# A graph layer pair on 6250 nodes: three stages joined into one program per engine, counts built two batches at a time

**Profiler page.** One profiled execution on the slowest core, in us unless ns is written; L12 is line 12 of the kernel. 1 busy time (PEld: TensorE's weight loads), 2 busy tenths in 40 slices (PEclk: granted clock), 3 DMA queues, 4 the chain that ended last, 5 costly groups with the idle time before them and its releaser, 6 DMA issues. The chain is left out here.

```text
span 2566.4 us, 47084 instructions
## 1 busy us (share of the span) xinstructions
PE 2417.1 (94%) x16097; PEld 1971.0 (77%) x16097; DVE 1934.5 (75%) x3196; ACT 1328.1 (52%) x2239; POOL 575.2 (22%) x629
## 2 busy tenths in 40 slices
PE   3899979999999999969999999699999999999996
PEld 2577657777777777745666666499999999999996
DVE  5788856666666666636777776599989898989896
ACT  4233338888888888833444444355343334333432
POOL 4699960000000000014444433000101010101010
PEclk6999989999999999989999999899999999999998
DMA  3111102322232232251122110467454645454643
GB/s 96 41 45 47 45 19 107 126 118 108 111 132 108 108 124 120 108 183 51 58 73 72 62 40 30 112 139 135 89 122 94 120 88 122 91 117 90 123 93 71
DMA packets 406001, 240.00 MB, mean 94 GB/s; under 512 B 326288, under 2 KB 397584, under 8 KB 399568
## 3 DMA queue, kind: packets, MB, share of 16 engines
q1 hardware_dynamic: 397536, 228.12, 32.3%
q10 hardware_dynamic: 7056, 6.43, 0.7%
q0 software_dynamic: 1248, 3.41, 0.5%
HBM read 48.38 MB, written 110.84 MB: 62 GB/s over the span
## 5 line engine op out<-in xcount | busy, mean ns | idle before, releaser
L1806 PE MATMUL d_acc<-d_rows_high,d_weights_high 128*128 128x258 f32 x2401 | 683.8, 285 | 6.1 <-DVE d_weights_low L1682 6.1
L1807 PE MATMUL d_acc<-d_rows_low,d_weights_high 128*128 128x258 f32 x2401 | 679.5, 283 | 0.0
L1808 PE MATMUL d_acc<-d_rows_high,d_weights_low 128*128 128x258 f32 x2401 | 679.2, 283 | 0.0
L1436 PE MATMUL b_pagg<-x_parts,b_counts 128*128 128x512 f32 x2401 | 657.1, 410 | 0.5 <-ACT b_counts L1477 0.5
L1756 ACT CAST d_weights_high<-d_weights 128x896 fp32r<-128x896 f32 x343 | 323.3, 944 | 502.9 <-PE d_acc L1808 292.7
L1436 PEld LDWEIGHTS b_pagg<-x_parts,b_counts 128*128 128x128 f32 x2401 | 424.3, 190 | 74.4 <-ACT b_counts L1477 1.1
L1806 PEld LDWEIGHTS d_acc<-d_rows_high,d_weights_high 128*128 128x128 f32 x2401 | 456.1, 190 | 10.2 <-DVE d_weights_low L1682 6.0
L1807 PEld LDWEIGHTS d_acc<-d_rows_low,d_weights_high 128*128 128x128 f32 x2401 | 456.2, 190 | 2.2 <-issue 2.2
L1808 PEld LDWEIGHTS d_acc<-d_rows_high,d_weights_low 128*128 128x128 f32 x2401 | 455.9, 190 | 0.0
L1121 DVE TENSOR_TENSOR b_lo_hot<-b_nodes,b_ends 128x1024 bf16<-128x1024 f16 x392 | 270.8, 691 | 212.0 <-PE b_pcounts L1447 211.6
L1682 DVE TENSOR_TENSOR d_weights_low<-d_weights,d_weights_high 128x896 fp32r<-128x896 f32 x343 | 372.5, 1086 | 54.3 <-ACT d_weights_high L1756 52.8
(11 more groups left out here) (163 smaller groups left out, 2794.3 us busy)
## 6 DMA issues: line engine op xcount, KB each, us to landing
edge_counts<-b_counts SPq DMA_DIRECT2D x49, 1568.0 KB, 5.2
node_table<-u_table SPq DMA_DIRECT2D x7, 903.0 KB, 4.9
qx<-in_x SPq DMA_DIRECT2D x49, 128.0 KB, 2.0
x_table<-x_tile ACTq DMA_DIRECT2D x49, 128.0 KB, 1.7
agg<-b_sums SPq DMA_DIRECT2D x49, 128.0 KB, 4.5
u_x<-x_table SPq DMA_DIRECT2D x7, 896.0 KB, 5.1
u_agg<-agg SPq DMA_DIRECT2D x7, 896.0 KB, 7.3
u_x<-in_x SPq DMA_DIRECT2D x7, 896.0 KB, 5.1
```

Of the source, the lines that this page charges most:

```text
L1436: last = nc.tensor.matmul(pagg[:, o, :], ca[:, o, hi, :], x1_parts[:, hi].rearrange("p m d -> p (m d)"), start=(hi == 0), stop=(hi == TILE ...
L1806: nc.tensor.matmul(acc[:, r, 0:HT], a, high[:, t, :], start=(t == 0), stop=False)
L1807: nc.tensor.matmul(acc[:, r, 0:HT], a, low[:, t, :], start=False, stop=False)
L1808: return nc.tensor.matmul(acc[:, r, 0:HT], b, high[:, t, :], start=False, stop=(t == TILES - 1))
```

**Starting point.**

| what | before |
| --- | --- |
| median of 3 runs | 2567.03 us (2564.61 to 2567.15) |
| profiled execution | 2568.14 us |
| its span, first to last instruction | 2566.4 us |
| TensorE busy | 2417.1 us (94%) |
| VectorE, ScalarE, POOL busy | 1934.5, 1328.1, 575.2 us |
| mean granted TensorE clock | 0.967 |
| DMA | 240.00 MB, 94 GB/s |

**Reference program.**

```python
# layer 0
x1 = attention over the 8 heads of each node (no edges)        # 6250 x 256
attn_out = segment_sum(x1[dst] * x1[src], dst)                 # = x1 * (A @ x1)
h = layernorm(x + attn_out @ O_w + O_b, ln1)
h = layernorm(h + relu(h @ f1_w + f1_b) @ f2_w + f2_b, ln2)
gi, gh = h @ gru_w_ih + gru_b_ih, h @ gru_w_hh + gru_b_hh      # reset, update and new gate
x = layernorm(x + gru(h))
# layer 1
h = x @ W;  s = h @ a[:256];  t = h @ a[256:]
e = exp(-leaky_relu(s[src] + t[dst], 0.2))
out = layernorm(x + relu(segment_sum(e * h[dst], src) / segment_sum(e, src)))
```

**Change tried.**

- Counting, update and last stage return a program per engine, and one block runs the three one behind the other. There is no barrier and no clear between them. Three semaphores stand in for the barriers: `over` (the last sums are there), `st_kept` (s and t are kept) and `flagged` (the flag is set).
- SP issues the first weights, then the rows of the update's group 0, inside the last step of counting. f1 and its bias join the first loads with a semaphore of their own, `ffn_in`; the wait for the rest moves from f1 to f2. Some tiles are placed so that an early load meets no living one: `whh`, `a` and `junk` live in tiles that later hold gates.
- SP loads the tables of groups 0 and 1 and the first seven tiles of counts in the update's group 1, behind the table's second store.
- TensorE adds up behind every second batch, 12 matmuls at a time.
- The diagonals and ones are gone: a spread is four fp32 matmuls of a column of s, broadcast, with the identity. Spreads 0 and 1 and their exps stand ahead of the flag. Around t = 0 and 1 of the first group, the low parts and two rounded rows change places.
- `prepare_edges` is a stage of its own, with its own border and 23 clears. The three joined stages share semaphores where they can, and 115 are cleared at the end.

The core of the diff, indentation left out of it:

```diff
@@ Kit.stage() uses @@
-        with kit.stage() as edges:
-            prepare_edges(nc, edges, c, a["dst"], a["pairs"])
-            parts = edges.sb("x1_parts", [P, TILES, 2, D], F32R)
-            with edges.stage() as k:
-                attention_rows(nc, k, c, w, a["x"], x1, parts)
-            with edges.stage() as k:
-                count_and_sum(nc, k, c, parts, a["dst"], a["src"], x1, agg, counts)
-            update_rows(nc, k, c, UpdateWeights(k, w), a["x"], x1, agg, xmid, table)
-        with kit.stage() as k:
-            weigh_and_sum(nc, k, c, a["src"], a["dst"], table, counts, sums, xmid, out)
+                prepare_edges(nc, k, memory, c, a["dst"], a["pairs"])
+            parts = memory.sb("x1_parts", [P, TILES, 2, D], F32R)
+            with kit.stage() as k:
+                attention_rows(nc, k, c, w, a["x"], x1, parts)
...
+                    @block.tensor
+                    def _(pe):
+                        counting["tensor"](pe)
+                        updating["tensor"](pe)
+                        weighing["tensor"](pe)
@@ count_and_sum, TensorE @@
-                            if use:
-                                for hi in range(EACH * b, EACH * b + EACH):
+                        if use and b % 2 == 1:
+                            for hi in range(EACH * (b - 1), EACH * (b + 1)):
                                     use_source_tile(hi)
@@ count_and_sum, SP, behind the loop @@
+                sp.wait_ge(ends_ready, TILES)
+                prefetch["weights"](sp)
+                sp.wait_ge(kept, BATCHES * TILES)
+                sp.wait_ge(summed, TILES - 1)
+                for o in range(2):
+                    sp.wait_ge(sums_stored[o], 16 * QUAD)
+                prefetch["rows"](sp)
                     sp.wait_ge(sums_ready[0], (TILES + 1) // 2)
                     sp.dma_start(agg[(TILES - 1) * P:TILES * P, :], sums[:, 0, :]).then_inc(sums_stored[0], 16)
@@ count_and_sum, VectorE, at its end @@
+                dve.wait_ge(sums_ready[0], (TILES + 1) // 2)
+                nc.vector.memset(walk.rank[:], 0.0).then_inc(over, 1)
@@ UpdateWeights @@
+        sp.dma_start(self.f1[:], split_rows(self.w["f1_w"])).then_inc(self.ffn_in, 16)
...
-        for name, dst in (("f1_w", self.f1[:]), ("f2_w", self.f2[:]), ("gru_w_hh", self.whh[:]), ("L1_W", self.w1[:, :, 0:D]),
+        for name, dst in (("f2_w", self.f2[:]), ("gru_w_hh", self.whh), ("L1_W", self.w1[:, :, 0:D]),
@@ update_rows, TensorE @@
                         if (g, n) == (0, 0):
-                            pe.wait_ge(weights.rest_in, weights.REST)
+                        pe.wait_ge(weights.ffn_in, weights.FFN)
...
+                    if (g, n) == (0, 0):
+                        pe.wait_ge(weights.rest_in, weights.REST)
                         rows_matmul(g, what, n, gT, weights.f2, FC, D, f2_summed)
@@ update_rows, SP @@
+                if g == 1:
+                    sp.wait_ge(table_stored, 16 * 2)
+                    flag = sp.value_load(c["flag"][0:1, 0:1], min_val=0, max_val=1)
+                    with sp.If(flag == 0):
+                        prefetch["tables"](sp)
@@ weigh_and_sum @@
-                    def diagonals(q):
...
-                        for t in range(q * per, min(TILES, (q + 1) * per)):
-                            last = nc.vector.tensor_scalar(diag[:, q % 2, t % per * P:(t % per + 1) * P], c["ident"][:],
-                                                           c["st"][:, t, 0:1], None, ALU.mult)
...
-                        nc.tensor.matmul(acc[:, GROUP, 0:at.stop - at.start], ones[:], diag[:, q % 2, 0:at.stop - at.start],
-                                         start=True, stop=True).then_inc(spread, 1)
+            for t in range(q * per, min(TILES, (q + 1) * per)):
+                col = t % per * P
+                last = nc.tensor.matmul(acc[:, GROUP, col:col + P], c["st"][:, t, 0:1].broadcast_to([P, P]), c["ident"][:],
+                                        start=True, stop=True)
+            last.then_inc(spread, 1)
...
+        def scalar(act):
+            act.wait_ge(st_kept, GROUPS)
                     nc.scalar.activation(t_cap[:], c["st"][:, :, 1], ACT.Exp, scale=1.0 - ALPHA).then_inc(exp_t, 1)
...
+                keep_spread(act, q)
+            act.wait_ge(flagged, 1)
```

More of the change, by code:

```diff
@@ L503, in ps @@
             return tmp.enter_context(nc.psum_tensor(name, shape, F32))
[L505 to L506 removed]
+        weights = UpdateWeights(nc, kit, tmp, w)
         at, xb, h1, hb, h2 = (sb(f"u_{s}", [P, GROUP, D]) for s in ("attn", "x_plus_bias", "h1", "h1_plus_bias", "h2"))
@@ new lines, in tensor @@
+                elif what == "xmid":
+                    pe.wait_ge(xm_ready, upto(g, n))
+                    turn(g, what, n, xm)
+                else:
+                    pe.wait_ge(evacuated["xmid"], upto(g, n))
+                    rows_matmul(g, what, n, xmT, weights.w1, KC, HT, table_summed)
+            pe.wait_ge(evacuated["xmid"], upto(GROUPS - 1, GROUP - 1))
+            pe.wait_ge(st_largest, 1)
+            nc.tensor.matmul(tp[0:1, 0, 0:P], ends[:, 2:3], c["ident"][:], start=True, stop=True).then_inc(st_turned, 1)
@@ L1488, in weigh_and_sum, with sync, step @@
-def weigh_and_sum(nc, kit, c, src, dst, table, counts, sums, xmid, out):
+        def sync(sp):
+            flag = sp.value_load(c["flag"][0:1, 0:1], min_val=0, max_val=1)
+            with sp.If(flag == 0):
+                def step(s, k, i, build, use):
+                    if use:
+                        o = 1 - k
+                        rows = bass.ds((s - 1) * P, P)
+                        sp.wait_ge(kept, BATCHES * s)
+                        sp.dma_start(counts[rows, :], c16[:, o].rearrange("p t w -> p (t w)")).then_inc(c16_stored[o], 16)
+                    if older(s, k, i):
+                        rows, n = older(s, k, i)
+                        sp.wait_ge(sums_ready[k], n + 1)
+                        sp.dma_start(agg[rows, :], sums[:, k, :]).then_inc(sums_stored[k], 16)
+                steps(sp, step)
+                sp.wait_ge(ends_ready, TILES)
[5 more added lines that the diff above has]
+                prefetch["rows"](sp)
+                sp.wait_ge(sums_ready[0], (TILES + 1) // 2)
+                sp.dma_start(agg[(TILES - 1) * P:TILES * P, :], sums[:, 0, :]).then_inc(sums_stored[0], 16)
+                for o in range(2):
+                    sp.wait_ge(c16_stored[o], 16 * ((TILES + 1 - o) // 2))
+                    sp.wait_ge(sums_stored[o], 16 * ((TILES + 1 - o) // 2))
+            with sp.Else():
+                edge_walk_sync(nc, sp, walk, dst, src, agg)
+                sp.wait_ge(over, 1)
+                prefetch["weights"](sp)
+                prefetch["rows"](sp)
@@ new lines, in scalar, with step @@
+        def scalar(act):
+            flag = act.value_load(c["flag"][0:1, 0:1], min_val=0, max_val=1)
+            with act.If(flag == 0):
+                def step(s, k, i, build, use):
+                    o = 1 - k
+                    for b in range(BATCHES if build else 0):
+                        act.wait_ge(built, BATCHES * s + b + 1)
+                        if b == 0 and use:
+                            act.wait_ge(summed, s - 1)
+                            act.wait_ge(c16_stored[k], 16 * (i + 1 - k))
+                        counted = pcnt[:, b % 2, :, 0:KEYS].rearrange("p j (t w) -> p t j w", w=WINDOW)
+                        rows = slice(b * BATCH * WINDOW, (b + 1) * BATCH * WINDOW)
+                        nc.scalar.copy(ca[:, k, :, rows].rearrange("p t (j w) -> p t j w", w=WINDOW), counted)
+                        nc.scalar.copy(c16[:, k, :, rows].rearrange("p t (j w) -> p t j w", w=WINDOW), counted).then_inc(kept, 1)
+                    if use:
+                        act.wait_ge(summed, s)
+                        act.wait_ge(sums_stored[o], 16 * i)
+                        nc.scalar.copy(sums[:, o, :], pagg[:, o, 0:D]).then_inc(half_kept, 1)
+                steps(act, step)
+            with act.Else():
+                edge_walk_scalar(nc, act, walk)
@@ L1490, in weigh_and_sum @@
+        return {"sync": sync, "tensor": tensor, "scalar": scalar, "gpsimd": gpsimd, "vector": vector, "walk": walk}
+def weigh_and_sum(nc, kit, c, src, dst, table, counts, sums, xmid, out, st_kept, flagged, norm_sems, first_walk, prefetch):
     cols = GROUP * P
```

1402 lines of the change are left out of this document (703 added, 699 removed).

**After the run.** Faster: a run takes 1.4% less time than it did.

| what | before | changed |
| --- | --- | --- |
| median | 2567.09 us (4 runs, 2564.61 to 2568.88) | 2528.57 us (4 runs, 2527.65 to 2531.71) |
| ratio | | 0.9856, 95% interval 0.9842 to 0.9870 |
| profiled execution, its span | 2568.14, 2566.4 us | 2528.87, 2527.2 us |

What follows compares the result with a forecast made beforehand. TensorE was taken as the bound in counting and the last stage, with other time at stage borders; terms of -12.7, -20, -12, +0.5, +1.9 and +3.5 sum to -38.8, giving 2528 us, range 2516 to 2551 before a 2 us cut.

Steps and rivals of the forecast that it cites:

- Counting: Counting stage: pairing batches leaves out 192 switches from counts to sums at 0.066 us each, -12.7 us.
- Border after counting: From the last counting matmuls to f2: earlier loads and split waits shorten the way, -20 us, range -15 to -24.
- The multiplication: Border after counting: agg's earlier load lets the multiplication start at about 1128 instead of 1135.73, -8 us.
- O: Border after counting: O no longer waits for the norms and starts some 1.7 us behind the multiplication instead of 7.8, -6.
- f1's -6: Border after counting: f1 waits for its own two loads alone, so its idle time of 6.04 us goes, -6.
- Border before the last stage: From flag to first product: spreads and exps run ahead, tables lie there already, -12 us, range -9 to -14.
- Diagonals: First group of the last stage: dropping VectorE's diagonals leaves TensorE, the bound, unchanged; 0 to +1 us, taken as +0.5.
- Clears: Semaphore clears: +1.9 us for the edges' own border and +3.5 for 145 instead of 90 at the end.
- (a): Rival for the counting stage: pairing batches gives nothing, 2541 us; chance 0.14.
- (b): Rival after counting: early loads queue or f2 waits for the rest, half the border's gain stays out, 2538 us; chance 0.10.
- (c): Rival in counting: with pairs TensorE waits for ScalarE's copies, slower, 2586 us at 0.3 a pair; chance 0.06.
- (d): Rival in the last stage's first group: VectorE was the bound, the diagonals' 8.1 us come off too, 2520 us; chance 0.12.

Runs made afterwards that it cites:

- e1: The changed kernel with sums behind every batch again instead of every second: 2544.67 us, ratio 0.9914.
- e3: The kernel before with sums behind pairs of batches and nothing else: 2550.29 us, ratio 0.9936.
- e7: The changed kernel with VectorE writing the diagonals again in the first group, into a tile nothing reads: 2528.65 us, ratio 0.9851.
- e8: The changed kernel with the tables of groups 0 and 1 and the first seven tiles of counts loaded behind the flag again: 2536.13 us, ratio 0.9880.
- e4: The changed kernel with the loads of x1 and agg for group 1 ahead of the rest of the weights: 2521.72 us, ratio 0.9833.
- e9: The changed kernel with the first f1 matmul waiting for the rest of the weights again: 2528.30 us, ratio 0.9850.
- e5: The kernel of e4 with semaphores cleared by ranges, 9 instructions where there were 198: 2509.62 us, ratio 0.9777.
- e6: The kernel of e5 with the loads of the first weights one step earlier, ahead of SP's last two full stores: 2504.00 us, ratio 0.9755.
- e11: The kernel before with semaphores cleared by ranges, 18 instructions instead of 233: 2553.87 us, ratio 0.9944.
- e10: The kernel of e4 with the first f1 matmul waiting for the rest of the weights again: 2531.18 us, ratio 0.9865.
- e12: The kernel of e6 with the first two spreads of s and their exps among the update's last table rows: 2506.61 us, ratio 0.9765.
- e2: The changed kernel with sums in pieces of three behind every four count matmuls, 16 switches a step instead of 4: 2604.86 us, ratio 1.0153.

**Why the prediction came out right, step by step.**

- **Counting: right in its mechanism, the price was too low.** The switch from counts to sums costs its longer first distance. I had both numbers, 0.066 from the period and 0.087 from the first distance, and took the first. The period's budget was wrong: I gave eight count matmuls 0.37 us from the rows' durations, but the starts of the earlier trace rows (702.41, 702.76) give them 0.35. With that, 1.84 - 0.35 - 6 x 0.233 leaves 0.09. Removed were 14.98 - 14.63 = 0.35 a step, 16.8 in 48 steps (e1, e3: 16.1 in the time). The Trainium skill ("TensorE: Matmul & The Clock Gate", Part 2, step on LDWEIGHTS) has weights load while earlier matmuls run. I had read out of this that a switch costs nothing, and it doesn't come out so here: 192 switches cost 16 us (e1). Whether the 0.09 are a weight load that came late or something else in the change of type and shape isn't shown.
- **Border after counting: -14.0 (up to -16.4 by other traces) instead of -20; the step that failed is "What is late next is f2, which now waits for the seven loads of the rest ... so 0".** I had looked for the next wait among the weights, and had the order of SP's loads in the listing: the change moves x1 and agg of group 1 behind the seven loads of the rest. VectorE's multiplications of group 1 stand in its queue ahead of normalisations of group 0, and the last f1 matmuls wait for these. This cost 5.2 us at f2 in the changed kernel's trace, 3.6 in those of e7 and e8, and 6.8 in the time (e4). The multiplication (-6.8 for -8) and O (-5.5 for -6) came nearly as summed. f1's -6 came too, as an earlier start, but was worth nothing (e9). By the prediction's own list of what would show it wrong, this part was wrong: the way to f2 leads over an idle time for a load, though not for one of the weights.
- **Border before the last stage: -12.9 for -12.** What it rests on is that the counts lie there already, more than on the table, while my chain of waits had the table alone (e8: 7.6 us for both). The rest, 5.3 us, is the border with its clears and the spreads ahead of the flag, which no run splits. The early loads cost the update nothing that shows: f2 to the flag takes 472.8 us, and 472.4 in e8, which hasn't got them. The 1.3 us that this stretch has grown by go with agg's late load: e4, e5 and e6 have the early loads and take 471.5 there, as the kernel before.
- **Diagonals: 0.5 for 0.5**, and VectorE was not the bound (e7). In the other traces of the new code the group takes 143.1 to 144.4 us, so 0.5 is the low end here as well.
- **Clears: +6.8 for +5.4.** The price was about right: 12.1 / 189 = 0.064 each by e5, 12.2 / 215 = 0.057 by e11. Both places took 0.7 more than forecast; which part of a border that is wasn't measured.
- **Later groups: -2.8, not forecast**, and scatter as far as the runs show (see the end).
- **That the total came out within 0.6 us is luck.** Counting gained 4.5 us more than forecast, the later groups 2.8, attention 1.1 and the border before the last stage 0.9. Against that, the border after counting gained 6.0 less, and f2 to the flag and the clears cost 1.3 and 1.4 more.
- The rivals: (a) is out by e1 and e3, (b) by e4 for the rest of the weights. Its other form, loads that queue on SP, was there in part: e6 shows 5.6 us of it left on the table. (c) is out by e3, (d) by e7.

The version of e6 beats both kernels: 2504.0 us, 24.6 less than the changed kernel and 62.9 less than the kernel before. For scale: pairs alone take 16.1 us off the kernel before (e3), and range clears alone take off 12.2 without any joining (e11).

**What to carry to other kernels.**

When loads are moved forward on a queue, write down for each load that is now behind them who waits for it and what stands behind that waiter on its engine; the load that was "not touched" is the one that became late here. Read the price of a switch between two kinds of matmul from the distances of starts, not from durations, and save it by grouping matmuls of one kind as far as the buffers reach. And clear semaphores by ranges before joining stages for the sake of their clears.

**What the runs showed of the hardware that was not expected.**

- A clear of one semaphore is an instruction of 0.038 us that comes every 0.07 or so (115 in 7.6 us in the changed kernel). One instruction that clears a long range takes 0.46 us at most (e5).
- The last stage loops over two groups per pass. TensorE pauses some 10 us ahead of the ends of the groups J = 2 and 4 as they are taken above, about where the next pass begins, and in no other group behind the first: 2.9 and 2.8 us in the kernel before, 2.0 and 3.3 in the changed one, 1.9 to 3.4 in e1, e4, e5, e7, e8, e10 and e12. The pauses alone don't make the -2.8. In all traces of the new code J = 2 takes 123.7 to 126.3 us and J = 4 124.7 to 127.2, with the same code there; the kernel before had 125.8 and 126.9. So the -2.8 is scatter of these two groups as far as the runs show. What the pauses wait for (one row names VectorE, one nothing) wasn't tried. Loads of instructions are a candidate: one of their two queues, q14, has 5 transfers in the 25 us around each pause of the changed kernel (1985 to 2010, 2235 to 2260), and 2 in the 25 us ahead of the end of J = 1 (1865 to 1890).
- agg's load of group 0 landed 9.2 us behind its issue in the changed kernel, 7.3 before. In e1, e2, e4, e5 and e7 to e10, where the weights go out just ahead of it too, it was 8.2 to 9.4. That they are the reason wasn't tested.
